# The last mixture-of-experts layer: plain scatter into a two-part table in place of an accumulating one

## The chip, the cores and the metric

One core of a Trainium2 chip runs one program, a chain of graph and feed-forward layers over 3,125 nodes with 256 features each, all in float32. The metric is the device time of one execution in microseconds, the median over runs.

## What is computed

Only the last of the eight layers is touched. Its input `x` (3125 x 256, the residual stream) is normalised to `n`, and the layer is, cut from the reference:

```
gate_logits = n @ gate_w + gate_b                 # 16 experts
topk_vals, topk_idx = top_k(gate_logits, 2)
topk_w = softmax(topk_vals)
h = relu(n @ w1[e] + b1[e]); expert_out = h @ w2[e] + b2[e]     # 256 -> 512 -> 256
moe = topk_w[0] * expert_out[first] + topk_w[1] * expert_out[second]
y = n + moe
x = x + (y - mean(y)) / sqrt(var(y) + eps) * gamma + beta
```

Each node has two results, one for each choice of expert, so there are 6,250 gated rows of 256 numbers to bring back to their nodes.

## The kernel before

**Layout.** Nodes lie in SBUF as 125 partitions by 25 tiles (`P` = 125, `NT` = 25); `x` and `y` are two such arrays (`y` holds `n`, in rows 258 words wide called `wide`: 256 features, then the node's number plus one, then the gate). `quads()` cuts the 25 tiles into six groups of four and one of one.

**Sending (`send_to_experts`, phase `L3f_send`).** DVE works out a slot for each node and choice. POOL then scatters the tagged rows by indirect DMA (L1658, 25 for the first choice, 25 for the second, 125 rows each) into `tagged_rows_by_expert`, sorted by expert and padded to tiles of 256 rows: 40 tiles, 10,240 slots for 6,250 rows. Between the two rounds DVE writes the second gates into `wide` (L1628) once the first 25 scatters have landed, and POOL waits for that. Beside it SP copies `y` into a DRAM table `rows_and_results` (L1588, 3,125 KB), which is where the results are later added.

**Experts (`run_experts`, phase `L3f`).** A loop over the 40 tiles. SP loads, for tile t: the first weights and their bias column (L1725, L1728; 512 KB and 2 KB), the next tile's rows (L1716), and, after DVE has written the results of tile t-2 (`written`), the second weights and bias (L1739, L1741). That wait stands in SP's program order ahead of the first weights of tile t+1. PE does for tile t the first product (L1773), the transposes of tile t+1 (L1757) and the second product of tile t-1 (L1784). ACT applies the ReLU (L1827) and copies the transposes (L1819). DVE reads tag and gate of a tile (L1887 to L1892: `node_at` is the node's row, or one of 256 spare rows for padding), and turns the product into the gated result (L1902 adds the bias, L1904 multiplies by the gate and raises `written`). POOL adds the two halves of the tile's results to the table with two indirect DMAs that accumulate (L1866, 128 rows of 1 KB each). As an accumulate reads and then writes, POOL waits before each tile until all adds of the tile before have landed (`tags.added`). DVE waits for `tags.added` before it takes a result buffer again (two buffers) or a tag buffer again (four).

**Last norm (`last_norm`, phase `L3f_last`).** SP loads the table back over `y`, seven loads by quad (L2014), gamma (L2016) behind the first, and then, in the same program order, stores the output by quad (L2020) when DVE has raised `ready`. DVE takes statistics of a quad (`row_statistics`, L1226 and seven small operations at L1233 to L1239) and then normalises the quad before it (L1987, L1989, L1992, L1993).

**Blanking.** Much earlier, in `degrees`, SP writes zeros into the tables in 14 pieces spread over the phase (L878); one piece is the 256 spare rows of `rows_and_results`.

Of the kernel before, what the change touches and what calls it, by code (L numbers as in the profile page):

```python
# [15 lines left out]
N = 3125  # L16
# [1528 lines left out]
class Tags:  # L1545


    def __init__(self, nc, ctx, a, wide, gates, totals, x, beta):
        self.pads, self.pads_i = a.take(2), a.take(2, dtype=I32)
        self.wide, self.gates, self.totals, self.x, self.beta = wide, gates, totals, x, beta  # L1550
        self.sent = ctx.enter_context(nc.semaphore("tagged_rows_sent"))
        self.added = ctx.enter_context(nc.semaphore("tagged_results_added"))


def send_to_experts(nc, name, c, a, y, one, two, slots, expert_of, table, numbering=None, tags=None):
# [14 lines left out]
    with Phase(nc, name) as ph:  # L1570
        step, counted, ready, set_ = (ph.sem(x) for x in ("dve_step", "counted", "slots_ready", "constants_set"))
        totals = ph.sem("totals_ready")
        kept, beta_loaded, gates_set = (ph.sem(x) for x in ("rows_kept", "beta_loaded", "gates_set"))
        sent = c["pool_dma"]
# [9 lines left out]
        if tags is not None:  # L1584
            @block.sync
            def _(sp):
                sp.dma_start(tags.beta[0], tags.beta[1].unsqueeze(0).to_broadcast([P, D])).then_inc(beta_loaded, 16)
                sp.dma_start(tags.totals[1:N + 1, :].rearrange("(t p) d -> p t d", p=P), y).then_inc(kept, 16)  # L1588
                sp.wait_ge(kept, 16)

        @block.vector
        def _(dve):
# [32 lines left out]
            if tags is not None:  # L1625
                st.done(dve.tensor_copy(tags.pads, tags.pads_i))
                dve.wait_ge(tags.sent, 16 * NT)
                dve.tensor_copy(tags.wide[:, :, D + 1], tags.gates[1]).then_inc(gates_set, 1)  # L1628
                dve.wait_ge(beta_loaded, 16)
                st.then(tt(tags.x, tags.x, across(tags.beta[0], NT), ALU.add))  # L1630
# [13 lines left out]
        def _(pool):  # L1644
# [5 lines left out]
            if tags is not None:  # L1650
                pool.iota(tags.pads_i, pattern=[[LANES, 2]], base=N + 1, channel_multiplier=1).then_inc(set_, 1)
            pool.wait_ge(ready, 1)
# [19 lines left out]
def run_experts(nc, name, c, a, table, expert_of, hidden, last, out_table, func, beside=None, numbering=None, tags=None):  # L1672
# [20 lines left out]
    with Phase(nc, name) as ph:  # L1693
# [164 lines left out]
        if tags is not None:  # L1858
            @block.gpsimd
            def _(pool):  # L1860
                def add(t, h, waits=True):
                    pool.wait_ge(written, t + 3)
                    if waits:
                        pool.wait_ge(tags.added, t * 32)
                    for s in range(2):
                        pool.indirect_dma_start(  # L1866
                            tags.totals, bass.IndirectOffsetOnAxis(ap=node_at[t % 4][:, s:s + 1].bitcast(U32), axis=0),
                            res[h][:, s, :], None, compute_op=ALU.add).then_inc(tags.added, 16)

                for t in range(tiles):  # L1870
                    add(t, t % 2, t > 0)
                pool.wait_ge(tags.added, 32 * tiles)

        @block.vector
        def _(dve):
# [3 lines left out]
            if tags is not None:  # L1879
                dve.sem_inc(read, 1)  # L1880

                def tag(t):
                    h, r = t % 2, t % 4
                    if t >= 4:
                        dve.wait_ge(tags.added, (t - 3) * 32)
                    dve.wait_ge(rows[h], t // 2 * 16 + 16)
                    dve.tensor_scalar(pad[r], xs[h][:, :, D], 0.5, None, ALU.is_lt).then_inc(step, 1)  # L1887
                    dve.tensor_copy(gate[r], xs[h][:, :, D + 1]).then_inc(step, 1)
                    dve.wait_ge(step, t * 4 + 2)
                    dve.tensor_tensor(pad[r], pad[r], tags.pads, ALU.mult).then_inc(step, 1)  # L1890
                    dve.wait_ge(step, t * 4 + 3)
                    dve.tensor_tensor(node_at[r], pad[r], xs[h][:, :, D], ALU.add).then_inc(step, 1)  # L1892
                    dve.wait_ge(step, t * 4 + 4)
                    dve.sem_inc(read, 1)

                def gated(t):
                    h = t % 2
                    dve.wait_ge(last_weights[h], t // 2 * 32 + 32)
                    dve.wait_ge(last_done, t + 3)
                    if t >= 2:  # L1900
                        dve.wait_ge(tags.added, (t - 1) * 32)
                    dve.tensor_tensor(res[h], ps_o[:, h, :, :], across(bl_sb[h], 2), ALU.add).then_inc(biased, 1)  # L1902
                    dve.wait_ge(biased, t + 1)
                    dve.tensor_tensor(res[h], res[h], over(gate[t % 4], D), ALU.mult).then_inc(written, 1)  # L1904

                tag(0)
                tag(1)
                for t in range(tiles):
                    if t + 2 < tiles:
                        tag(t + 2)  # L1910
                    gated(t)
                return
# [54 lines left out]

def last_norm(nc, name, a, totals, x, y, gamma, out):

    stats = a.take(NT, 6, rows=P)  # L1970
    mean, root, spare = (a.take(NT, rows=P) for _ in range(3))
    g = a.take(D, rows=P)
    with Phase(nc, name) as ph:
        loaded, step, asked, rooted, ready, stored = (
            ph.sem(s) for s in ("loaded", "dve_step", "root_asked", "root_ready", "quad_ready", "stored"))
# [4 lines left out]
        def _(dve):  # L1980
# [14 lines left out]
            for q, (first, n) in enumerate(quads()):  # L1995
                dve.wait_ge(summed[q], 16)
                row_statistics(dve, st, y, stats, mean, root, spare, range(first, first + n)).then_inc(asked, 1)
# [13 lines left out]
        def _(sp):  # L2011
            of = totals[1:N + 1, :].rearrange("(t p) d -> p t d", p=P)
            for q, (t, n) in enumerate(quads()):
                sp.dma_start(y[:, t:t + n, :], of[:, t:t + n, :]).then_inc(summed[q], 16)  # L2014
                if q == 0:
# [704 lines left out]
def residual_layers(nc, w, out):  # L2720
# [12 lines left out]
    tagged_rows = dram("tagged_rows_by_expert", (PAIR_ROWS, D + 2))  # L2733
    totals = dram("rows_and_results", (N + 1 + 2 * LANES, D))
    pair_results = dram("results_by_expert", (PAIR_ROWS, D))

    with ExitStack() as ctx:
# [5 lines left out]
        def node(at, rows=P):  # L2743
# [34 lines left out]
        degrees(nc, "degrees", c, Arena(arena, TMP_AT, EARLY_AT), edges, degree, chain, clears[2], all_clear[2],  # L2778
                [lanes(pair_rows), lanes(tagged_rows), lanes(totals[N + 1:N + 1 + 2 * LANES, :]), lanes(starts_table)], [ends])
        dense_sum(nc, "L0g_sum", c, tmp(), adjacent, y, features=yt, own=eps1, beside=(chain_w, 26))  # L2780
# [24 lines left out]
        def sparse_experts(name, e, a, spare, one, two, w_one, w_two, target, hidden, last_layer, func,  # L2805
# [11 lines left out]
            if tags:  # L2817
# [98 lines left out]
        beta = a.take(D, rows=P)  # L2916
        tags = Tags(nc, ctx, a, wide, (w_one, w_two), totals, x, (beta, w["L3_ffn_beta"]))
        sparse_experts("L3f", 16, a, Arena(arena, LATER_AT, YT_AT), one, two, w_one, w_two, y,
                       [(w["L3_ffn_w1"], w["L3_ffn_b1"])], (w["L3_ffn_w2"], w["L3_ffn_b2"]), ACT.Relu, tags=tags)
        last_norm(nc, "L3f_last", a, totals, x, y, w["L3_ffn_gamma"], out)  # L2920


# [57 lines left out]
```

## Time and profile before

| | us |
|---|---|
| median of three runs | 4870.77 (4870.76, 4870.77, 4881.26) |
| the profiled execution | 4873.52, of it the span of instructions 4871.7 |
| sending: first scatter to end of the last | 4351 to 4440 |
| expert loop: first row load to the last accumulate's issue | 4442 to 4803 |
| last norm: first load to the end of the span | 4809.4 to 4871.7 |

The profile is one execution. A row of the groups gives busy time and what ended the idle time before it; a row of the stretches gives, for each engine, its busy time and number of instructions, then PE's granted clock, the mean busy share of the core's 16 DMA engines, and the rate. q1 is the queue that SP's DMAs go through, q0 the one of POOL's indirect DMAs.

### The profile page before, as it was taken

The page shows a single profiled execution, that of the slowest core. Times are in us where ns is not written, and L with a number is a line of the kernel's source. Part 1 is how long each engine was busy: PE and PEld are TensorE (multiplying, and loading weights), DVE is VectorE, ACT ScalarE, POOL GpSimd, SP SyncE. Part 2 cuts the span into 40 slices and gives each one's busy share as a digit, 9 for nine tenths or more (in the row PEclk, how much of TensorE's full clock was granted, in tenths as well). Part 3 has the DMA queues.
Part 4 walks back from the last instruction along what each step waited for, and adds up shares of the span by engine and source line. Part 5 has one row for each costly group of instructions (what it writes and reads, how often), then busy time and mean ns, then how long its engine had stood idle before and what let it go on. Part 6 is the DMA issues. An engine that isn't in the chain of part 4 may idle for free. (4 is left out here: it accounts for less than half of the span.)

```text
span 4871.7 us, 42278 instructions
## 1 busy us (share of the span) xinstructions
PE 3438.3 (71%) x14988; PEld 2405.9 (49%) x14988; DVE 1969.5 (40%) x3764; ACT 675.7 (14%) x1219; POOL 2605.0 (53%) x1958
## 2 busy tenths in 40 slices
PE   3534000798889718679998998899999539944883
PEld 3423000344334517558856444788555328843772
DVE  8977000232334576540185850335221273331224
ACT  0000000001445403200022001000233210001221
POOL 2887888566667566367650036784677600024331
PEclk9999999999999859879999999999999769967996
DMA  8223554452221228644201430244212114415884
GB/s 334 1 13 97 153 158 94 140 146 49 18 18 1 34 56 213 163 131 148 88 19 65 149 117 14 80 148 139 34 37 51 38 68 166 147 51 132 199 198 118
DMA packets 412206, 490.41 MB, mean 101 GB/s; under 512 B 226130, under 2 KB 343122, under 8 KB 400268
## 3 DMA queue, kind: packets, MB, share of 16 engines
q1 hardware_dynamic: 208414, 346.73, 22.0%
q0 software_dynamic: 175488, 38.05, 10.6%
q10 hardware_dynamic: 28136, 103.44, 5.5%
q8 instruction: 100, 1.64, 0.1%
q14 instruction: 68, 0.56, 0.0%
HBM read 340.10 MB, written 147.69 MB: 100 GB/s over the span
## 5 line engine op out<-in xcount | busy, mean ns | idle before, releaser
L375 POOL DMA_INDIRECT attention_edges_by_digit<-arena x562 | 616.1, 1096 | 567.1 <-DVEq L368 338.4
L735 POOL DMA_INDIRECT edge_weights<-arena x392 | 656.6, 1675 | 374.0 <-DMA edge_weights<-arena 209.0
L735 POOL DMA_INDIRECT edge_counts<-arena x392 | 628.7, 1604 | 225.4 <-issue 135.7
L1055 DVE TENSOR_TENSOR arena<-arena 128x2500 f32<-128x2500 uint16 (+2 forms) x128 | 346.0, 2703 | 596.6 <-PE L0g_sum_sum L990 183.0
L990 PE MATMUL L0g_sum_sum<-arena 125*128 125x500 f32 (+1 forms) x700 | 267.0, 542 | 414.9 <-DVE arena L1055 414.9
L1418 PE MATMUL L0g_mlp_out<-arena 128*128 128x500 f32 (+1 forms) x1008 | 385.3, 545 | 55.8 <-DVE arena L1372 43.3
L990 PEld LDWEIGHTS L0g_sum_sum<-arena 125*128 125x128 f32 x700 | 125.4, 191 | 552.1 <-DVE arena L1055 415.0
L2520 POOL DMA_INDIRECT arena<-gat_src_rows,arena x282 | 272.9, 968 | 141.1 <-issue 141.1
L1418 PEld LDWEIGHTS L0g_mlp_out<-arena 128*128 128x128 f32 x1008 | 182.0, 192 | 259.0 <-issue 246.4
L994 PE MATMUL L2g_sum_sum<-arena 125*125 125x256 f32 x1250 | 272.1, 381 | 12.7 <-DVE arena L1055 12.7
L994 PE MATMUL L1g_sum_sum<-arena 125*125 125x256 f32 x1250 | 273.0, 382 | 10.1 <-DMA arena<-edge_weights 10.1
L994 PE MATMUL L3g_sum_sum<-arena 125*125 125x256 f32 x1250 | 272.3, 381 | 10.4 <-DVE arena L1055 10.4
L990 PE MATMUL L2g_sum_sum<-arena 125*128 125x500 f32 (+1 forms) x700 | 265.7, 541 | 12.3 <-DVE arena L1055 12.3
L994 PEld LDWEIGHTS L2g_sum_sum<-arena 125*125 125x125 f32 x1250 | 236.0, 189 | 48.8 <-DVE arena L1055 13.1
L994 PEld LDWEIGHTS L1g_sum_sum<-arena 125*125 125x125 f32 x1250 | 236.6, 189 | 46.5 <-DMA arena<-edge_weights 10.5
L994 PEld LDWEIGHTS L3g_sum_sum<-arena 125*125 125x125 f32 x1250 | 236.1, 189 | 46.5 <-DVE arena L1055 10.8
L1866 POOL DMA_INDIRECT rows_and_results<-arena x80 | 124.3, 1554 | 240.6 <-DMA rows_and_results<-arena 121.0
L1645 POOL IOTA arena<- 1x30 int32 (+1 forms) x2 | 0.3, 154 | 452.0 <-ACTq L141 447.8
L820 DVE TENSOR_TENSOR arena<-equal_t,arena 128x2048 bf16<-128x2048 f32 x98 | 223.9, 2285 | 6.0 <-DVE arena L838 5.1
L2350 PE MATMUL L2f_gat_sums_out<-arena 128*125 128x256 f32 x800 | 203.2, 396 | 0.0
L990 PEld LDWEIGHTS L2g_sum_sum<-arena 125*128 125x128 f32 x700 | 125.1, 191 | 152.1 <-issue 137.7
L1773 PE MATMUL L3f_h<-arena 128*128 128x256 f32 x640 | 153.9, 394 | 41.5 <-DMA arena<-in_L_ffn_b 40.6
(452 smaller groups left out, 5262.7 us busy)
## 6 DMA issues: line engine op xcount, KB each, us to landing
arena<-edge_counts SPq DMA_DIRECT2D x240, 625.0 KB, 5.0
arena<-in_L_ffn_w SPq DMA_DIRECT2D x84, 512.0 KB, 4.4
edge_weights<-arena ACTq DMA_DIRECT2D x25, 1562.5 KB, 5.4
edge_counts<-arena ACTq DMA_DIRECT2D x24, 1562.5 KB, 34.4
arena<-edge_weights SPq DMA_DIRECT2D x30, 1250.0 KB, 5.6
arena<-in_L_ffn_expert_w SPq DMA_DIRECT2D x90, 256.0 KB
arena<-tagged_rows_by_expert SPq DMA_DIRECT2D x40, 258.0 KB, 5.2
tagged_rows_by_expert<-arena SPq DMA_DIRECT2D x6, 1562.5 KB
```

What stands on the lines that cost most here:

```text
L375: pool.indirect_dma_start(table, bass.IndirectOffsetOnAxis(ap=self.slot[k][:, t:t + 1].bitcast(U32), axis=0), self.rec[k][:, t:t + 1], Non ...
L735: pool.indirect_dma_start(self.tables[k], bass.IndirectOffsetOnAxis(ap=self.idx[:, t:t + 1].bitcast(U32), axis=0), self.val[:, t:t + 1], N ...
L820: tt(eq[:, h, 0:WIN * WIN * LANES].rearrange("p (t f) -> p t f", t=WIN), across(ps_t[:, h, :], WIN), over(edges.idx_f[:, w * WIN:w * WIN + ...
L990: last = pe.matmul(ps[:, h, m, 0:cols], rows[:, s, m * LANES:(m + 1) * LANES], now[0:P, at:at + cols], start=start, stop=stop)
L994: last = pe.matmul(ps[0:P, h, j, 0:D], now[0:P, at + j * P:at + (j + 1) * P], rows[:, s, :], start=start, stop=stop)
L1055: dve.tensor_tensor(cells[:, k % n_f, 0:w], raw[:, k % n_raw, 0, 0:w], raw[:, k % n_raw, 1, 0:w], ALU.add).then_inc(converted, 1)
L1418: last = pe.matmul(ps[:, fo, 0:cols], w[:, k, fo * LANES:(fo + 1) * LANES], rhs[:, k, at:at + cols], start=(i == 0), stop=(i == len(parts) ...
L1645: pool.iota(index_i, pattern=[[1, tiles]], base=0, channel_multiplier=0).then_inc(set_, 1)
L1773: done = pe.matmul(ps_h[s][:, m, 0:PAIR_TILE], w_sb[s][h][:, k, m * LANES:(m + 1) * LANES], of[:, k, :], start=(k == 0), stop=(k == ins[s] ...
L1866: pool.indirect_dma_start(tags.totals, bass.IndirectOffsetOnAxis(ap=node_at[t % 4][:, s:s + 1].bitcast(U32), axis=0), res[h][:, s, :], Non ...
L2350: last = pe.matmul(out, self.h[:, g % 2, m, j * P:(j + 1) * P], self.w2[x % 2][:, m, :], start=False, stop=(m == self.m - 1))
L2520: pool.indirect_dma_start(to, None, table, bass.IndirectOffsetOnAxis(ap=at.bitcast(U32), axis=0))\
```

## The change

The accumulating scatter becomes a plain one into a table `results_by_node` with a row for each node and choice (rows 1 to 3125 for the first choice, 3126 to 6250 for the second) and, behind these, a spare row for every padded slot. The copy of `y` into the table goes away, as does the blanking of the spare rows. POOL no longer waits between tiles; DVE waits only for the scatters of the tile that used the same buffer. The last norm loads both parts of the table, into two buffers of their own, and DVE adds them to `y`, tile by tile, before the statistics.

```diff
@@ class Tags @@
-        self.added = ctx.enter_context(nc.semaphore("tagged_results_added"))
+        self.added = [ctx.enter_context(nc.semaphore(f"tagged_results_sent{h}")) for h in range(2)]
@@ send_to_experts @@
-                sp.dma_start(tags.totals[1:N + 1, :].rearrange("(t p) d -> p t d", p=P), y).then_inc(kept, 16)
-                sp.wait_ge(kept, 16)
...
-                dve.tensor_copy(tags.wide[:, :, D + 1], tags.gates[1]).then_inc(gates_set, 1)
+                st.done(dve.tensor_scalar_add(tags.wide[:, :, D], tags.wide[:, :, D], float(N)))
+                st.then(dve.tensor_copy(tags.wide[:, :, D + 1], tags.gates[1]))
+                dve.sem_inc(gates_set, 1)
...
-                pool.iota(tags.pads_i, pattern=[[LANES, 2]], base=N + 1, channel_multiplier=1).then_inc(set_, 1)
+                pool.iota(tags.pads_i, pattern=[[LANES, 2]], base=2 * N + 1, channel_multiplier=1).then_inc(set_, 1)
@@ run_experts, POOL @@
-                def add(t, h, waits=True):
+                for t in range(tiles):
+                    h = t % 2
                     pool.wait_ge(written, t + 3)
-                    if waits:
-                        pool.wait_ge(tags.added, t * 32)
                     for s in range(2):
                         pool.indirect_dma_start(
-                            tags.totals, bass.IndirectOffsetOnAxis(ap=node_at[t % 4][:, s:s + 1].bitcast(U32), axis=0),
-                            res[h][:, s, :], None, compute_op=ALU.add).then_inc(tags.added, 16)
-
-                for t in range(tiles):
-                    add(t, t % 2, t > 0)
-                pool.wait_ge(tags.added, 32 * tiles)
+                            tags.results, bass.IndirectOffsetOnAxis(ap=node_at[t % 4][:, s:s + 1].bitcast(U32), axis=0),
+                            res[h][:, s, :], None).then_inc(tags.added[h], 16)
+                for h in range(2):
+                    pool.wait_ge(tags.added[h], 32 * turns)
@@ run_experts, DVE @@
-                        dve.wait_ge(tags.added, (t - 3) * 32)
+                        dve.wait_ge(tags.added[h], (t // 2 - 1) * 32)
...
-                    dve.tensor_tensor(pad[r], pad[r], tags.pads, ALU.mult).then_inc(step, 1)
+                    dve.scalar_tensor_tensor(pad[r], tags.pads, float(t * PAIR_TILE), pad[r], ALU.add, ALU.mult).then_inc(step, 1)
...
-                        dve.wait_ge(tags.added, (t - 1) * 32)
+                        dve.wait_ge(tags.added[h], t // 2 * 32)
@@ last_norm @@
+    results = [home, a.take(NT, D, rows=P)]
...
-                dve.wait_ge(summed[q], 16)
+                dve.wait_ge(summed[q], 32)
+                for i, of in enumerate(results):
+                    for t in range(first, first + n):
+                        if i:
+                            dve.wait_ge(added, 2 * first + t - first + 1)
+                        dve.tensor_tensor(y[:, t, :], y[:, t, :], of[:, t, :], ALU.add).then_inc(added, 1)
+                dve.wait_ge(added, 2 * (first + n))
...
-            of = totals[1:N + 1, :].rearrange("(t p) d -> p t d", p=P)
+            of = [totals[1 + i * N:1 + i * N + N, :].rearrange("(t p) d -> p t d", p=P) for i in range(2)]
             for q, (t, n) in enumerate(quads()):
-                sp.dma_start(y[:, t:t + n, :], of[:, t:t + n, :]).then_inc(summed[q], 16)
+                for i in range(2):
+                    sp.dma_start(results[i][:, t:t + n, :], of[i][:, t:t + n, :]).then_inc(summed[q], 16)
@@ residual_layers @@
-    totals = dram("rows_and_results", (N + 1 + 2 * LANES, D))
+    results = dram("results_by_node", (2 * N + 1 + pair_tiles(16) * PAIR_TILE, D))
...
-                [lanes(pair_rows), lanes(tagged_rows), lanes(totals[N + 1:N + 1 + 2 * LANES, :]), lanes(starts_table)], [ends])
+                [lanes(pair_rows), lanes(tagged_rows), lanes(starts_table)], [ends])
...
-        last_norm(nc, "L3f_last", a, totals, x, y, w["L3_ffn_gamma"], out)
+        last_norm(nc, "L3f_last", a, results, node(LATER_AT), x, y, w["L3_ffn_gamma"], out)
```

## Rows read from the trace of the kernel before

**Rows 1.** Stretches: sending, expert loop, last norm's loads, last norm's stores.
```profile
4391.00:4440.00 49.00, 0.00 (x0) 0.00 (x0) 6.54 (x1) 0.00 (x0) 36.02 (x25) 0.50 0.25 66
4464.00:4790.00 326.00, 286.86 (x1352) 242.29 (x1351) 70.64 (x220) 92.01 (x188) 118.12 (x76) 0.99 0.81 196
4823.00:4836.00 13.00, 0.00 (x0) 0.00 (x0) 12.31 (x36) 0.41 (x2) 0.00 (x0) 0.50 0.34 109
4841.00:4862.00 21.00, 0.00 (x0) 0.00 (x0) 19.89 (x55) 0.62 (x3) 0.00 (x0) 0.50 0.34 121
```

**Rows 2.** Waits of the expert loop, 4464 to 4790: in total, times, longest.
```profile
POOL rows_and_results L1866 <- DMA rows_and_results<-arena: 118.1, 21, 6.3
DVE arena L1902 <- DMA rows_and_results<-arena: 67.4, 12, 6.0
PE L3f_h L1773 <- DMA arena<-in_L_ffn_b: 39.0, 23, 2.4
```

**Rows 3.** Timeline of the expert loop: start, duration, what; two neighbouring tiles, and the ends.
```profile
4471.85 3.48 PE L1773 MATMUL L3f_h<-arena 128*128 128x256 f32 x10 [2.17 <-DMA arena<-in_L_ffn_b]
...
4498.87 0.69 DVE L1904 TENSOR_TENSOR arena<-arena 128x512 f32<-128x512 f32 x1
...
4501.79 3.63 PE L1784 MATMUL L3f_o<-arena 128*128 128x256 f32 x16
...
4502.21 0.37 SPq L1728 DMA_DIRECT2D arena<-in_L_ffn_b  x1
...
4505.52 0.69 DVE L1902 TENSOR_TENSOR arena<-L3f_o,arena 128x512 f32<-128x512 f32 x1 [5.42 <-DMA rows_and_results<-arena]
...
4507.19 3.73 PE L1773 MATMUL L3f_h<-arena 128*128 128x256 f32 x16 [1.76 <-DMA arena<-in_L_ffn_b]
...
4784.11 3.73 PE L1773 MATMUL L3f_h<-arena 128*128 128x256 f32 x16 [2.12 <-DMA arena<-in_L_ffn_b]
```

**Rows 4.** DMA queues, 4501.6 to 4507.2: packets, MB, share of 16 engines.
```profile
q1 hardware_dynamic: 1558, 1.27, 72.1%
q0 software_dynamic: 281, 0.26, 32.3%
```

**Rows 5.** DMA queues, POOL's alone: expert loop (4464 to 4790), then sending (4391 to 4440).
```profile
q0 software_dynamic: 10861, 9.90, 22.0%
...
q0 software_dynamic: 3200, 3.25, 25.1%
```

**Rows 6.** Groups by line on POOL: busy us, mean ns of one.
```profile
L1866 POOL DMA_INDIRECT rows_and_results<-arena x80 | 124.3, 1554 | 240.6 <-DMA rows_and_results<-arena 121.0 <-DVE arena L1904 102.0 <-issue 17.7
L375 POOL DMA_INDIRECT attention_edges_by_digit<-arena x562 | 616.1, 1096 | 567.1 <-DVEq L368 338.4 <-issue 210.8 <-SPq L141 12.6
```

**Rows 7.** Timeline of the last tile's results and of the start of the last norm.
```profile
4795.59 0.69 DVE L1904 TENSOR_TENSOR arena<-arena 128x512 f32<-128x512 f32 x1
...
4799.32 1.55 POOL L1866 DMA_INDIRECT rows_and_results<-arena  x1 [2.81 <-DMA rows_and_results<-arena]
4801.18 1.55 POOL L1866 DMA_INDIRECT rows_and_results<-arena  x1 [0.30 <-issue]
4809.44 0.33 SPq L2014 DMA_DIRECT2D arena<-rows_and_results  x1
...
4822.35 1.41 DVE L1226 BATCH_NORM_STATS2 arena<-arena 125x6 f32<-125x256 f32 x4 [3.42 <-DMA arena<-rows_and_results]
...
4829.09 1.40 DVE L1226 BATCH_NORM_STATS2 arena<-arena 125x6 f32<-125x256 f32 x4
...
4862.88 0.43 DVE L1993 TENSOR_TENSOR arena<-arena 125x256 f32<-125x256 f32 x1
```

**Rows 8.** Issue to landing: the last accumulates (from 4795 on), then the 50 scatters of L1658.
```profile
DMA to landing us min/median/max: 3.6/3.6/3.7
...
DMA to landing us min/median/max: 3.6/3.9/10.1
```

**Rows 9.** Timeline of sending: DVE sets the second gates.
```profile
4390.64 0.19 DVE L1628 COPY arena<-arena 125x25 f32<-125x25 f32 x1 [37.40 <-DMA tagged_rows_by_expert<-arena]
```

More of the change, by code:

```diff
@@ L1545, with __init__ @@
 class Tags:
-    def __init__(self, nc, ctx, a, wide, gates, totals, x, beta):
+    def __init__(self, nc, ctx, a, wide, gates, results, x, beta):
         self.pads, self.pads_i = a.take(2), a.take(2, dtype=I32)
-        self.wide, self.gates, self.totals, self.x, self.beta = wide, gates, totals, x, beta
+        self.wide, self.gates, self.results, self.x, self.beta = wide, gates, results, x, beta
         self.sent = ctx.enter_context(nc.semaphore("tagged_rows_sent"))
-        self.added = ctx.enter_context(nc.semaphore("tagged_results_added"))
+        self.added = [ctx.enter_context(nc.semaphore(f"tagged_results_sent{h}")) for h in range(2)]
 def send_to_experts(nc, name, c, a, y, one, two, slots, expert_of, table, numbering=None, tags=None):
@@ L1572, in send_to_experts @@
         totals = ph.sem("totals_ready")
-        kept, beta_loaded, gates_set = (ph.sem(x) for x in ("rows_kept", "beta_loaded", "gates_set"))
+        beta_loaded, gates_set = (ph.sem(x) for x in ("beta_loaded", "gates_set"))
         sent = c["pool_dma"]
@@ L1965, in finished, with last_norm @@
             self.fetched.finished(h, 2 * len(range(h, NT, RING)))
-def last_norm(nc, name, a, totals, x, y, gamma, out):
+def last_norm(nc, name, a, totals, home, x, y, gamma, out):
     stats = a.take(NT, 6, rows=P)
@@ L1972, in last_norm @@
     g = a.take(D, rows=P)
+    results = [home, a.take(NT, D, rows=P)]
     with Phase(nc, name) as ph:
+        added = ph.sem("results_added")
         loaded, step, asked, rooted, ready, stored = (
@@ L2916, in residual_layers @@
         beta = a.take(D, rows=P)
-        tags = Tags(nc, ctx, a, wide, (w_one, w_two), totals, x, (beta, w["L3_ffn_beta"]))
+        tags = Tags(nc, ctx, a, wide, (w_one, w_two), results, x, (beta, w["L3_ffn_beta"]))
         sparse_experts("L3f", 16, a, Arena(arena, LATER_AT, YT_AT), one, two, w_one, w_two, y,
                        [(w["L3_ffn_w1"], w["L3_ffn_b1"])], (w["L3_ffn_w2"], w["L3_ffn_b2"]), ACT.Relu, tags=tags)
-        last_norm(nc, "L3f_last", a, totals, x, y, w["L3_ffn_gamma"], out)
+        last_norm(nc, "L3f_last", a, results, node(LATER_AT), x, y, w["L3_ffn_gamma"], out)
 def inverse(nc, name, degree, inv, first, c=None, inv_row=None):
```

## The prediction

> **What bounds the kernel now.** The layer has three stages, and each has another limit. I read the stretches first [rows 1], to see which engine or which transfer is full in each, then the waits of the expert loop [rows 2], then its timeline [rows 3].
>
> In the **last norm** nothing computes but DVE, yet DVE isn't the limit that matters most. While the table is loaded the DMA engines show a busy share of 0.34 and 109 GB/s, and while the output is stored 0.34 and 121 GB/s, without a gap [rows 1]. A share that stands still at a third while the queue is never empty is the ceiling of this stream, not spare room. Loads and stores go through SP's one program, loads first: some 3.3 MB of loads at 109 GB/s, then 3.2 MB of stores at 121 GB/s, make 30 + 26 = 56 us of the 62 us between the first load and the end. DVE ends its last operation at 4863.3 [rows 7], 8 us before the end of the span; the stores still draining close it. Here the Trainium skill speaks (DMA: Bandwidth & Descriptors, "Why a DMA increments its semaphore by 16 and not by 1"): a DMA runs on the largest number of engines up to 16 that divides the slowest dimension, which for 125 partitions is 5. By that rule 5/16 = 0.31 is full, and the trace agrees with its 0.34.
>
> In the **expert loop** two rows look as if the adds bounded it: POOL waits 118.1 us for landed adds and DVE 67.4 us [rows 2]. The timeline says otherwise. The second product starts at 4501.79 and takes 3.63, so it ends at 4505.42, and DVE's L1902 starts at 4505.52 [rows 3]. I find the same 0.1 us in all 40 tiles. The add had landed just before; nobody waits for it on the path. What PE does wait for is the first weights, 39.0 us in 23 waits [rows 2], nearly all on every second tile. Their chain is: DVE raises `written` at 4499.56, SP issues the second weights, then the first weights and their bias at 4502.21, which PE takes at 4507.19 [rows 3]. The landing takes 5 us because the DMA engines are full then: q1 has 72.1% and q0, the adds, 32.3% of that stretch [rows 4]. The sum passes 100%, and 281 packets of adds lie in it. From the first to the last of 36 tiles, which are the outer rows of the timeline [rows 3], the loop takes 312.3 us, 17.35 a pair.
>
> **The change, part by part.**
>
> *Twice the loads in the last norm.* 3125 more rows of 1 KB, 3.2 MB, on a stream that is already full. At 109 GB/s they cost 29.4 us; at the 121 of the stores 26.4 us [rows 1]. I take 29.4, since the loads run beside DVE as now. Here a rule of the skill gives another sum. By the same page ("Anatomy of one DMA") the data moves at 436 GB/s, and the load would cost an estimated 7.3 us and hide in DVE's time. The row measures a quarter of that rate for just this stream, and I go by the row.
>
> *Fifty additions on DVE.* One of 125x256 takes 0.43 us, as the last L1993 does [rows 7], with the step between 0.45, so 3.6 us a quad. A quad now takes 4829.09 - 4822.35 = 6.74 us [rows 7]; it will take 10.4. Does that pass the stream? The second quad's two parts arrive after 2.1 MB, about 4830.5; from there five steps of 10.4 and the short end bring DVE's last operation to about 4891. The stream's loads end near 4870 and its stores near 4898, and quad 5, ready at about 4889, meets a backlog of 2 us. So the additions cost nothing beyond the stream. If the stream were faster they would be late next: DVE at 4891 and about 3 us for a last small store, 4894, which is 22 us after the 4871.7 of now. As the two limits lie that close, a bubble of up to 2 us is in the range.
>
> *No wait between the tiles' scatters.* On the path this is worth nothing in the loop (above). At the end it is worth something: the last tile is written at 4796.28, but its adds start at 4799.32 and 4801.18 [rows 7] and land 3.6 us after issue [rows 8]. Plain, the first starts at 4796.56. A plain scatter of 128 rows, if of one word each, keeps POOL 1.10 us against 1.55 for an add [rows 6]. So, with the 0.30 between two, the second starts at about 4798.0 and lands 3.9 us later [rows 8], at 4801.9 in place of 4804.8: a gain of 3 us (2 to 4).
>
> *Plain packets in place of accumulating ones.* Share times stretch times 16, over the packets: an add packet holds an engine 0.220 x 326 x 16 / 10861 = 106 ns, a plain one of the sending stage 0.251 x 49 x 16 / 3200 = 61 ns [rows 5]. The difference, over 256 rows on 16 engines, is 0.71 us a tile. It comes off a stretch in which the engines are full and PE waits at its end [rows 4], so I take all of it, once a pair: 18 pairs, 12.7 us (0.71 x 18). The bounds are far apart. Below, POOL will issue both scatters right after `written`, where 21 times now it waits for the tile before [rows 2], so they stand more squarely ahead of the weights; I let that leave 3 us. Above, the stretch could shrink by more than packet time, since an add also reads; I let that give 22 us, over half of PE's 39.0.
>
> *Small things.* The copy of `y` runs from the start of sending, 29 us at the stream's 109 GB/s [rows 1], inside the 90 us that POOL's issues set, and if that cover were gone it would gain those 29: as it is, nothing. DVE's extra addition before the second gates lies on POOL's wait [rows 9] and costs 0.2 us. The new tag operation replaces one of the same size. The spare-row piece is one of 14 in a phase that POOL sets: nothing.
>
> **The sum:** + 29.4 - 3.0 - 12.7 + 0.2 = + 13.9, rounded to + 14. Against the profiled execution of 4873.5 that is 4887.5; against the median of the runs, 2.7 us lower, 4885. A measurement of this kernel tells about 0.3%, 14.6 us, from no change, so the likeliest case stands on that bound.
>
> **The rivals.**
>
> *Slower, plainly:* the weights land no earlier, since the scatters move forward into their stretch. It needs the 45 ns a packet (106 less 61) to be made up by the earlier start. The sum is then 29.4 + 0.2 - 3.0 - 3 = + 23.6, or 4894. For it: both scatters will be issued within 3 us of `written`. Against it: already 281 of the packets lie in the full stretch, so little can be added.
>
> *Faster:* the adds bound the loop after all, as [rows 2] suggest, or the stretch is so freed that PE never waits. Its price is all 39.0 us of PE's waits: 29.4 + 0.2 - 3.0 - 39.0 = - 12.4, 4858. To come out faster by more than the bound it needs in addition that the loads cost a few us less. It decides from 0.1 us between PE's end and L1902 in any tile; there is none. To pay for the last norm alone, 26 us must be won, twice my own estimate.
>
> *The stream isn't full:* loads and additions overlap better and DVE sets the end. The end is then the 4894 worked out above, 22 us later than now in place of 29.4: 22 + 0.2 - 3.0 - 12.7 = + 6.5, or 4877. Against it: the share of 0.34 doesn't rise even where no store and hardly any addition is under way.
>
> **How the numbers follow.** Forecast 0.55, slower rival 0.2, the stream not full 0.15, faster rival 0.1. The forecast's own range is 4875 to 4893: 5 to 22 us won in the loop, 26 to 31 us lost at the end. Half of it and all of the slower rival lie above the bound, half of the faster rival below the lower one. The range 4868 to 4897 leaves out the faster rival and the top of the slower one. Chances: faster 0.05, same 0.43, slower 0.52.
>
> **What would show it.** In the changed profile: first load of the last norm to the end near 91 us, its DMA share flat at 0.34 throughout; DVE idle between the first quads, busy after; q0 near 61 ns a packet in the loop; a pair of tiles at 16.6 us in place of 17.35; the first load 3 us closer to the last L1904. I am wrong if the last norm grows by much less than 26 us, if the pair doesn't change, or if the first load's distance from the last L1904 stays at 13.9 us.

## The result and the profile after

The changed kernel takes 4899.39 us in the median of ten runs (4884.19 to 4913.19), the kernel before 4873.19 beside it (4862.60 to 4884.54): ratio 1.005, 95% interval 1.0032 to 1.0067, that is 16 to 33 us slower, with 24 in the middle. The forecast was + 14 in a range of - 3 to + 26: the sign was right, the size too small, and the median lies 2 us over the upper end of 4897. The difference of 24 alone would lie inside the range; the kernel before itself stood 2.4 us higher in these runs than in the three of the forecast. Ratios leave out single executions over 1.5% above the fastest of their kernel; there was one, of best_before (4899 us).

Single executions of either kernel vary by 20 us and more, but not in the stages that the change touches. The start of the last layer alone (SP's load of `beta`, L1587) lies anywhere between 4331 and 4356 us over the traces of this study, by work that is the same in every kernel but for the blanking of a few tables. So I read each trace by stages, counted from the layer's own first instructions.

| us | before | changed | difference | forecast |
|---|---|---|---|---|
| sending: load of `beta` to the first row load | 100.8 | 101.9 | + 1.1 | + 0.2 |
| loop: first row load to the last written result | 354.7 | 349.3 | - 5.4 | - 12.7 |
| end of the loop: last written result to the first load of the norm | 13.2 | 11.0 | - 2.1 | - 3.0 |
| last norm: first load to the end of the span | 62.3 | 87.1 | + 24.8 | + 29.4 |
| sum | | | + 18.4 | + 13.9 |

The spans differ by 4890.8 - 4871.7 = 19.1; the 0.7 that is left lies ahead of the layer. Of the loop's 5.4, some 1.7 are no work of the change either: PE's clock fell once more in the trace of before. The table of loops below takes that out. The last norm first, since it decides the sign. These are its stretches in the changed kernel (engines' busy time, then PE's granted clock, DMA share, GB/s), the last of them in the stores:

```profile
4823.00:4836.00 13.00, 0.00 (x0) 0.00 (x0) 10.77 (x31) 0.21 (x1) 0.00 (x0) 0.50 0.34 116
4865.00:4880.00 15.00, 0.00 (x0) 0.00 (x0) 14.13 (x41) 0.41 (x2) 0.00 (x0) 0.50 0.34 121
```

The share is flat at the 0.34 of [rows 1], and the loads run at 116 GB/s where the old ones ran at 109. The timeline of the same stage, SP's queue, DVE's additions for the second quad and its last operation:

```profile
4803.72 1.06 SPq L2020 DMA_DIRECT2D arena<-results_by_node  x2
...
4809.17 47.40 SPq L2020 DMA_DIRECT2D arena<-results_by_node  x12
...
4824.86 2.78 DVE L2000 TENSOR_TENSOR arena<-arena 125x256 f32<-125x256 f32 x8 [4.63 <-DMA arena<-results_by_node]
...
4856.61 26.77 SPq L2026 DMA_DIRECT2D out<-arena  x7
...
4880.41 0.43 DVE L1992 TENSOR_TENSOR arena<-arena 125x256 f32<-125x256 f32 x1
```

SP can issue its last load only at 4856.6, 53 us after the first, since each issue takes some 4 us (47.40 for 12) behind loads that haven't drained; only then do the stores start. DVE waits for the second quad, then runs without a wait and is done at 4880.8, 10 us before the end. Eight additions take 2.78 us, 0.35 apiece where I had put 0.45.

The loop, as [rows 2, 3, 4, 5] showed it before: the waits (4464 to 4785), the timeline of one tile and the first and last of the 36, the queues in the stretch from SP's first weights to PE's start on them (4502.9 to 4508.5), and POOL's queue over the loop.

```profile
POOL results_by_node L1865 <- DVE arena L1901: 258.5, 38, 25.6
...
PE L3f_h L1773 <- DMA arena<-in_L_ffn_b: 35.3, 25, 2.4
```
```profile
4472.90 1.73 PE L1773 MATMUL L3f_h<-arena 128*128 128x256 f32 x4 [2.17 <-DMA arena<-in_L_ffn_b]
...
4499.82 0.69 DVE L1901 TENSOR_TENSOR arena<-arena 128x512 f32<-128x512 f32 x1
...
4500.79 0.96 POOL L1865 DMA_INDIRECT results_by_node<-arena  x1 [7.19 <-DVE arena L1901]
...
4503.16 0.37 SPq L1728 DMA_DIRECT2D arena<-in_L_ffn_b  x1
...
4508.43 0.91 PE L1773 MATMUL L3f_h<-arena 128*128 128x256 f32 x3 [2.06 <-DMA arena<-in_L_ffn_b]
...
4780.52 3.73 PE L1773 MATMUL L3f_h<-arena 128*128 128x256 f32 x16 [1.77 <-DMA arena<-in_L_ffn_b]
```
```profile
q1 hardware_dynamic: 1674, 1.38, 78.2%
q0 software_dynamic: 96, 0.26, 11.8%
```
```profile
q0 software_dynamic: 3646, 9.96, 7.8%
```

POOL's waits for landed transfers are gone, and its queue holds the engines for 7.8% of the loop in place of 22.0, with 3646 packets for as many bytes as 10861 carried [rows 5]. That frees 2.5 us of all 16 engines for each pair of tiles (0.220 x 17.35 - 0.078 x 17.09), more than the 1.4 of my estimate and the 0.7 of it that I credited. It isn't freed as I reckoned: a plain packet holds an engine 110 ns (0.078 x 321 x 16 / 3646) and not 61, but a tile has 96 of them and not 256. Yet the bias that PE waits for is issued at 4503.16 and used at 4508.43, 5.3 us later, where it took 5.0 [rows 3], and PE still waits 35.3 us. The 36 tiles take 4780.52 - 4472.90 = 307.6 us, 17.09 a pair against 17.35. The engines got free, and the weights came hardly earlier: over the loop (4464 to 4770) the bias lands 4.8 us after its issue in the median, where it took 4.9.

### The profile page after: what moved, and what is told of

Its sections match the earlier page's. It is cut to its first block and busy times, and to the rows that moved or that the text cites. A ratio compares the mean times of both kernels' runs of the same rounds, so it can differ in the third digit from the quotient of the medians.

```text
span 4890.8 us, 42295 instructions
## 1 busy us (share of the span) xinstructions
PE 3431.9 (70%) x14988; PEld 2400.6 (49%) x14988; DVE 1987.4 (41%) x3815; ACT 675.5 (14%) x1219; POOL 2558.9 (52%) x1958
## 5 line engine op out<-in xcount | busy, mean ns | idle before, releaser
L1865 POOL DMA_INDIRECT results_by_node<-arena x80 | 77.0, 962 | 278.6 <-DVE arena L1901 266.4
```

What stands on the lines that cost most here:

```text
L1865: pool.indirect_dma_start(tags.results, bass.IndirectOffsetOnAxis(ap=node_at[t % 4][:, s:s + 1].bitcast(U32), axis=0), res[h][:, s, :], No ...
```

## The experiments

**Each half alone.** Two kernels split the change: the sending and the loop of the changed kernel with the old last norm, and the old loop with the new last norm.

```diff
# loop_alone: last norm as before
-                    sp.dma_start(results[i][:, t:t + n, :], of[i][:, t:t + n, :]).then_inc(summed[q], 16)   # for i in range(2)
+                sp.dma_start(results[0][:, t:t + n, :], of[0][:, t:t + n, :]).then_inc(summed[q], 16)       # results[0] is y
# norm_alone: both loads from the one table
+            of = [totals[1:N + 1, :].rearrange("(t p) d -> p t d", p=P) for i in range(2)]
```

> The sending, the expert loop and the end of the loop as changed (plain scatter, no wait between tiles, no copy of y); the last norm as before: one load of each quad over y, no additions (so the second choices' results and the normalised rows are left out of the sum). Theory A (plain packets free the DMA engines for the weights, as predicted): the loop from first row load to the last written result is 12 us shorter than before's 354.7, the whole kernel 15 us faster. Theory B (what the profile of the changed kernel shows: the landing of the weights is set by their own queue, not by the scatter's share): the loop is only 5 to 6 us shorter, the end of the loop 2 us, the whole 6 to 8 us faster. Theory C (the loop's gain in that one profile was chance): loop within 2 us of before.

> The sending and the expert loop as before (accumulating adds, with their wait); the last norm as changed, with both its loads taken from the one table, and 50 additions (so the sums are not the layer's). Theory A (the stream of 125-partition transfers is full): from the first load to the end of the span 87 us as in the changed kernel against 62.3 before, a quarter of it more, the whole 25 us slower, with the DMA share flat at 0.34. Rival (DVE sets it): 22 us, with DVE's last operation within 3 us of the end.

loop_alone: ratio 0.9986 (0.9973 to 0.9999), 7 us faster; loop 351.8, its end 11.0, last norm 62.0. norm_alone: ratio 1.0049 (1.0031 to 1.0066), 24 us slower; loop 354.7, its end 13.3, last norm 87.6 with DVE's last operation at 77.2. Stage by stage the halves don't act on each other. Theory A holds for the norm, and for the loop theory A falls: B's total is borne out, but the loop in this trace is only 2.9 us shorter than before.

**Stream or DVE.** The changed kernel with half the loads and all the additions.

```diff
-    results = [home, a.take(NT, D, rows=P)]
+    results = [home, home]          # and one load a quad
```

> The changed kernel with only the first part of the table loaded, and that one added twice (the second choices' results are left out): 50 additions, half the loads. If the stream alone sets the last norm: first load to the end of the span falls from 87 us to about 62. If DVE is as near as I worked out (10 us before the stream's end): it falls only to about 80, with DVE's last operation about 76 us after the first load, for the additions then have nothing to hide behind.

```profile
4865.36 0.42 DVE L1992 TENSOR_TENSOR arena<-arena 125x256 f32<-125x256 f32 x1
```

The last norm takes 76.8 us: 10 less than with both loads, 15 more than with neither. DVE is done 68.8 us after the first load (at 4796.96), against 53.9 before. So the stream set the end, as predicted, but the additions stood right behind it: alone they would cost 15 of the 25 us. I had put 22 for that case.

**What holds the stream.** The old kernel with every transfer of the last norm cut by partitions.

```diff
-                sp.dma_start(y[:, t:t + n, :], of[:, t:t + n, :]).then_inc(summed[q], 16)
+                for lo, hi in ((0, 112), (112, P)):
+                    sp.dma_start(y[lo:hi, t:t + n, :], of[lo:hi, t:t + n, :]).then_inc(summed[q], 16)     # the stores alike
```

> The kernel before, with each load and store of the last norm cut in two by partitions, 112 and 13, and nothing else. If the 125 partitions hold the stream at a third of the engines, the loads run at two to three times the 109 GB/s, DVE becomes the bound, and first load to the end of the span falls from 62.3 to 52 to 55 us, the whole by 8 to 10 us. If the ceiling of 110 to 121 GB/s is one of the memory or of one queue: 62 us as before.

```profile
4821.00:4826.00 5.00, 0.00 (x0) 0.00 (x0) 0.90 (x3) 0.73 (x1) 0.00 (x0) 0.50 0.69 167
4826.00:4831.00 5.00, 0.00 (x0) 0.00 (x0) 3.25 (x14) 0.21 (x1) 0.00 (x0) 0.50 1.09 253
```
```profile
4821.73 8.56 SPq L2018 DMA_DIRECT2D arena<-rows_and_results  x12
```

SP issues the loads in 9.9 us (4820.4 to 4830.3) in place of the 27 of before. The share is 0.69 near their start and 1.09 in the 5 us behind it, at 253 GB/s, 2.3 times the 109 of before, and the last norm takes 54.0 us. So the ceiling of a third wasn't one of the memory or of the queue; it went with the cut of the 125 partitions. (That it is the 112 and not just a cut in two that does it, no run separates.) That is the rule of the Trainium skill named in the prediction (DMA: Bandwidth & Descriptors, "Why a DMA increments its semaphore by 16 and not by 1"): 125 partitions go on 5 engines, 112 on 16, 13 on 13. The trace agrees as far as it goes: 0.34 where 5 of 16 is 0.31, and over three times that with the cut. The whole came to 0.9988 (0.9974 to 1.0001), too little to tell alone, though the 8.3 us of the stage are there.

The same cut in the changed kernel:

> The changed kernel with each load and store of the last norm cut in two by partitions, 112 and 13. With that cut the kernel before came to 54.0 us in the last norm, DVE's last operation at 49.9. Here DVE has 50 additions more, at the 0.35 us apiece that its trace shows, 17.4 us: last operation at 67, the last norm 71 us against 87. The doubled loads then cost nothing, the additions all of the 17.

Last norm 73.4, DVE's last operation at 69.6; ratio to the kernel before 1.0022 (1.0007 to 1.0038). As expected but for 2 us: with the stream opened, the additions cost 19.5 us over the 54.0 of the same cut without them, close to the 17.4 that DVE takes for them.

**What a scatter costs the loop.** Since the freed engines gave next to nothing, I took the scatters out altogether, and put the old wait back.

```diff
# no_scatter
-                        pool.indirect_dma_start(tags.results, ..., res[h][:, s, :], None).then_inc(tags.added[h], 16)
# plain_wait
+                    if t > 0:
+                        pool.wait_ge(tags.added[1 - h], (t + 1) // 2 * 32)
```

> The changed kernel with the 80 scatters of the loop left out, and the waits on them; the last norm loads another table of the same shape (so no result reaches the output). If the weights' landing is bound by what shares the DMA engines with them, the scatter's remaining 7.8% of the engines (0.66 us a tile) comes off again, and first row load to the last written result falls from 349 to 352 us to about 338. If the landing is set by SP's own queue: no change, 348 to 352, and the first bias still lands 4.8 us after its issue.

> The changed kernel with the wait between tiles put back: POOL scatters a tile only when the scatters of the tile before have landed. Predicted: the wait is worth nothing in the loop, so first row load to the last written result stays at 349 us as in the changed kernel, and only the end of the loop grows, by 1 to 3 us. Rival (the wait was what the loop gained from): 354 to 355 us.

Without scatters the loop takes 338.3 us, so contention is real: it is 11 to 13.5 us shorter than with the plain ones and 14 to 16 shorter than with the accumulating ones. That the first figure matches the expected one is no proof of its reasoning, since the accumulating ones hold three times the engine time for 3 us more. And with the wait put back the loop takes 353.9, the rival's figure. That looks as if the wait "that nobody waits for" was what the loop gained from. But two rows of plain_wait speak against it: POOL was held for landed scatters only 6 times, where it was 20 times before, and PE's clock fell three times in that loop.

```profile
POOL results_by_node L1867 <- DMA results_by_node<-arena: 34.4, 6, 6.0
```
```profile
4607.44 5.41 PE L1773 MATMUL L3f_h<-arena 128*128 128x256 f32 x16 [1.90 <-DMA arena<-in_L_ffn_b]
```
```profile
4607.80:4611.10 3.30, 3.30 (x9) 2.67 (x8) 0.77 (x4) 0.58 (x2) 1.63 (x2) 0.50 0.69 214
```

**Dips of the clock.** For 3.4 us the granted clock is 0.50, which is the 1.2 GHz level, and one first product takes 5.41 us where it takes 3.73 at 1.00 (2.4 GHz): 1.7 us more. Each such dip stands at a first product for which PE had just waited 1.8 to 2.9 us, so the next weights' chain starts that much later. The kernel before has two dips in one trace and one in another, so a single trace can't credit them to a change. (A loop with longer waits may well get more of them; no run shows that.) The table further down gives the loop as measured and, as an estimate, less 1.7 us for each dip. So read, plain_wait takes 348.8 where the plain loops without the wait take 347.5 to 348.4: the wait costs about 1 us with plain scatters, not the 5 that the rival says.

Two runs asked whether the last, small part of SP's queue, or the moment of the scatter, sets the landing.

```diff
# bias_pieces
-                        sp.dma_start(b_sb[s][h], b[bass.ds(ex, 1), :].rearrange("e (m p) -> p (e m)", p=LANES))
+                        sp.dma_start(b_sb[s][h], b[bass.ds(ex, 1), :].rearrange("e (p m) -> p (e m)", p=LANES))
# late_scatter
+                    if h == 0 and t + 3 < tiles:
+                        pool.wait_ge(multiplied[0], (t + 5) * units + 1)
```

> The changed kernel with the first bias read in pieces of four words a partition instead of one word (128 pieces for 512, so the biases stand in another order). If the landing that PE waits for is set by SP's own queue, whose last part is these 512 small pieces: it shortens from 4.8 us by 0.5 to 1 us, and the loop from 350 us by 18 times that, to 332 to 341. If it is a fixed latency: no change.

> The changed kernel with every even tile's two scatters held back until PE has begun the first product three tiles on, which is when the weights that PE waited for have landed; odd tiles' scatters as in the changed kernel. Without scatters the loop took 338.3 us, with them 349 to 352, with the accumulating ones, half of them starting 2 us late, 354.7. If it is the moment that costs (the plain scatters stand right ahead of the first weights that PE waits for): the loop falls to 340 to 345. If each scatter costs the same wherever it stands: 349 to 352.

bias_pieces: 351.2 us, as measured no change. But this trace has four dips; less these it is 344.4, some 3.5 us shorter than the same loop otherwise (347.9), and the bias lands 4.6 us after its issue, where it takes 4.8. So the 512 small pieces are a small part of the landing, 0.2 us where I expected 0.5 to 1, and not nothing.

late_scatter: 357.3 us, longer and not shorter. That run doesn't test the moment cleanly, for DVE now waits for the scatters ahead of reading a tag, and gets to a finished product late:

```profile
DVE arena L1886 <- DMA results_by_node<-arena: 140.2, 17, 9.1
```
```profile
4526.87 0.69 DVE L1901 TENSOR_TENSOR arena<-L3f_o,arena 128x512 f32<-128x512 f32 x1 [0.24 <-DVE arena L1891]
...
4535.65 5.14 PE L1773 MATMUL L3f_h<-arena 128*128 128x256 f32 x16 [2.91 <-DMA arena<-in_L_ffn_b]
```

PE ended that product at 4525.37, and DVE started 1.5 us later in place of 0.1. This happens in 14 of the 40 tiles, by 0.5 to 2.0 us. It is on the path, since SP's weights stand behind `written`: PE's next wait is 1.8 to 3.1 us behind each of these 14, and 1.3 to 1.4 us behind the five in the same place of a pair that were on time. The 14 come to 15.3 us. What the run was meant to show, it shows in the landing: with half of the scatters held back the bias lands in 4.4 us (4464 to 4770), near the 4.2 of the loop without any, where the changed kernel takes 4.8. Less DVE's 15.3 and the four dips (6.5 us, since one is shorter), 357.3 becomes 335.5, an estimate that stands 1 us from no_scatter's 336.6. So the moment does seem to count: by this estimate, scatters that don't stand ahead of the weights that PE waits for cost about nothing. A run that holds them back without holding DVE wasn't made.

The changed kernel once more, to see what its stages vary by:

> The changed kernel once more, to see what its stages vary by. Last norm 87 to 88 us, end of the loop 11.0 us; loop 349 to 352, since the one trace of it gave 349.3 and two kernels with the same loop gave 351.6 and 351.8. A loop of 345 or 355 would mean that the differences between 349 and 355 can't be told apart in single traces.

Loop 349.4, its end 11.0, last norm 87.4, sending 101.7.

**Kind, number or bytes.** Four more.

```diff
# add_no_wait (table blanked before)
-                            res[h][:, s, :], None).then_inc(tags.added[h], 16)
+                            res[h][:, s, :], None, compute_op=ALU.add).then_inc(tags.added[h], 16)
# half_rows
-                    for s in range(2):
+                    for s in range(1):
# quarter_bytes
-                            res[h][:, s, :], None).then_inc(tags.added[h], 16)
+                            res[h][:, s, 0:D // 4], None).then_inc(tags.added[h], 16)
```

> The changed kernel with accumulating scatters (into its own table with a row for each node and choice, blanked before), and still no wait between tiles: the packets of before at the moments of the changed kernel. If the kind of packet costs and the old wait only spread it out of the way: the loop grows from 350 to 357 to 362 us. If the kind costs nothing on the path: 349 to 352, and what the changed kernel gained was the wait's.

> The changed kernel with only the first of the two scatters of each tile (half of the results are left out, and the last norm loads another table). Without scatters the loop took 338.3 us, with both 350.7 on average. If the cost goes with bytes or with rows: 344 to 345. If only the second one stands in the way of the weights: 339 to 341. If the first: 349 to 350.

> The changed kernel with both scatters, of the first 64 of each row's 256 words (three quarters of the results are left out, and the last norm loads another table): as many rows, a quarter of the bytes. If the cost goes with bytes: 341 to 342. If it goes with the number of rows and of DMAs: 349 to 352.

> The kernel before once more. Loop 354 to 355 us as in two of the three traces with its loop, or 352 as in the third; the last norm 62.3 and the end of the loop 13.2 us, which don't vary by more than 0.3.

Both half_rows and quarter_bytes leave out part of the results and load another table in the last norm; quarter_bytes also addresses its table in rows of 64 words. The loop in all traces that keep its order of work, in us; the landing is the median from the bias's issue (4464 to 4770):

| scatters of the loop | loop | dips | loop less 1.7 a dip | landing | q0's share |
|---|---|---|---|---|---|
| accumulating, with the wait (before, before_again, norm_alone, split_before) | 354.7, 353.7, 354.7, 351.9 | 2, 1, 2, 1 | 351.3, 352.0, 351.3, 350.2 | 4.9 to 5.0 | 22% |
| plain, with the wait (plain_wait) | 353.9 | 3 | 348.8 | 4.8 | 7.8% |
| accumulating, without the wait (add_no_wait) | 348.8 | 0 | 348.8 | 4.8 | 23% |
| plain, without the wait (changed, after_again, loop_alone, one_load, split_after) | 349.3, 349.4, 351.8, 351.6, 350.9 | 1, 1, 2, 2, 2 | 347.6, 347.7, 348.4, 348.2, 347.5 | 4.7 to 4.8 | 7.8% |
| plain, half of the rows (half_rows) | 343.6 | 1 | 341.9 | 4.6 | 3.9% |
| plain, a quarter of the bytes (quarter_bytes) | 337.5 | 0 | 337.5 | 4.3 | 2.1% |
| none (no_scatter) | 338.3 | 1 | 336.6 | 4.2 | 0 |

POOL's queue in add_no_wait (4464 to 4770):

```profile
q0 software_dynamic: 10368, 9.44, 23.3%
```

As measured, the groups with and without the wait touch (351.9 and 351.8). Less the dips they part: 351.2 on average, 348.8, 348.8, 347.9. So the kind of packet is worth 0.9 us without the wait and 2.4 with it, and the wait 0.9 with plain scatters and 2.4 with accumulating ones; together 3.3 us. Each of these steps rests on a single trace on one side or on both, in groups that still spread by 1 to 2 us. With three times the engine share of plain ones, accumulating packets cost at most a fifth of what I forecast. What the scatters themselves cost is 11 us with all of the bytes, 5 with half, 1 with a quarter in as many rows: not the number of rows, then. And it is the landing of the bias that carries it: 0.6 us more than without scatters, once a pair, is 11 us over 18 pairs.

**A version that beats both.** PE's wait in the loop comes from an issue that stands behind `written` in SP's order. Moving it ahead, with the partition cut, gives for the kernel before and for the changed one:

```diff
+                if tags is not None:
+                    if more:
+                        load_first(t + 1, 1 - h)      # first weights and bias of the next tile
+                    ex = sp.value_load(expert_of[0:1, bass.ds(t, 1)], min_val=0, max_val=e - 1)
                 sp.wait_ge(last_done, t + 1)
                 sp.wait_ge(written, t + 1)
```

> The kernel before with that cut, and with SP's order in the loop changed: the first weights and bias of tile t+1 are issued before SP waits for the written results of tile t-2, not behind that wait. If PE's waits in the loop come from the issue standing behind that wait, they all go: a pair of tiles falls from 17.3 to about 15.0 us, first row load to last written result from 354.7 to about 316, and the whole kernel is 45 to 50 us faster than before. If the landing is then late because more transfers share the engines at once: a gain of 10 to 20 us in the loop.

> The changed kernel with that cut and with SP's order in the loop changed as in the faster version of the kernel before: the loop at the pace of PE, 305 us (a pair 14.75) as there, since neither sort of scatter is then on the path; end of the loop 11 to 12.5 us against 14.5; last norm 71 us against 53.8. So it stays about 15 us behind the same version of the kernel before, and ahead of the unchanged kernel before by 35 to 45 us (ratio 0.991 to 0.993).

The former: ratio 0.9889 (0.9867 to 0.9911), 54 us faster than the kernel before; loop 305.0, last norm 53.8. The latter: 0.9928 (0.9908 to 0.9948), 35 us faster; loop 304.7, its end 11.0 against 14.5, last norm 73.5. Its loop is full of PE (stretch of the former):

```profile
4460.00:4730.00 270.00, 270.00 (x1320) 236.25 (x1319) 70.15 (x216) 89.64 (x183) 113.68 (x74) 1.00 0.96 230
```

The loop came out 11 us shorter than the 316 expected, since no wait of PE was left at all. 270.00 us of matmul in 270.00, the granted clock 1.00, which is the 2.4 GHz level, and the DMA share at 0.96. Both scatters are off the path then, the wait between tiles too, and the plain table costs its 20 us in the last norm for 3.5 at the end of the loop.

## Why the prediction was right or wrong

- *Twice the loads, + 29.4.* Right in kind: the stream of 125 partitions was full, the stores closed the span, DVE ended 10 us earlier. The measured 24.8 to 25.4 is less. Part of that is the rate: I took the old loads' 109 GB/s, and the new ones ran at 116 (27.6 us). The stores' rate, my lower bound of 26.4, was the nearer one; the last 1 to 2 us no row explains. The prediction's other sum for these loads, 7.3 us from a rate of 436 GB/s, is out by more than three: the stream reached 121.
- *Fifty additions, nothing.* Right, and closer to the edge than the sum says: 0.35 us each and not 0.45, and 15 us if the loads hadn't hidden them (one_load), 20 with the loads opened (split_after).
- *No wait between the tiles, nothing in the loop, 3 us at its end.* Nearly right. DVE did start 0.1 us after PE in all 40 tiles, and does after the change. Less the dips, the wait is worth 0.9 us with plain scatters and 2.4 with accumulating ones, one trace each, by a path that neither the semaphores nor a run here shows. At the end of the loop I put 3.0 and it was 2.1.
- *Plain packets for accumulating ones, - 12.7.* **This is the step that failed.** I took packet time on the engines for the price of the landing. The kind of packet turned out to be worth 0.9 to 2.4 us, and kind and wait together 3.3. More engine time was freed than I had reckoned (2.5 us a pair against the 0.71 credited), and the landing that PE waits for still went only from 4.9 or 5.0 us to 4.8. The rows held a warning: the shares of [rows 4] pass 100%, and in split_before SP's queue alone reads 1.09. Packet times that overlap like this are not time that one transfer takes from another. What the loop pays for is the scatters that are under way beside the weights, 11 us, and these the change keeps: fewer bytes lower it, and so, by the estimate from late_scatter, does a later moment. By which resource the bytes act, no run here shows.
- *Small things, + 0.2.* Sending takes 101.7 to 101.9 in every kernel with the change there, against 100.8, 100.9, 101.3, 101.4 and 101.3 with the old one: 0.3 to 1.1 us more. Nothing of the removed copy came back, as predicted.
- *The rivals.* The "slower, plainly" one, + 23.6, is nearest the ratio's + 24, partly by luck: it leaves the loop 3 us, and 3.3 is what it gained, but not for the rival's reason. Starting the scatters earlier ate up nothing; without the wait the loop is shorter, not longer. The faster rival fell: loop_alone has all that the change gives the loop and its end, and it is 7 us. The third fell too, for the stream was full; its 22 us for DVE alone were 15.

One sum of the prediction is off in itself: the parts given for the forecast's own range (5 to 22 us won in the loop, 26 to 31 lost, 3 at the end of the loop) make 4872 to 4894 and not 4875 to 4893.

The stages sum to about + 19 to + 21 (sending 0.8, loop - 3 to - 5, its end - 2.1, last norm + 25.1). The ratio's middle is 24, its interval reaches down to 16; the rest of 3 to 5 isn't in any stage of the layer that I can point at. With 3.3 us in place of 12.7, and 25 in place of 29.4, the sum of the forecast comes to + 19.

## What to carry to other kernels

A DMA share that stood still at a third while its queue was never empty was a ceiling of the transfer's shape: look at the partition count before adding bytes to such a stream, and cut it in two if the count divides badly. Before crediting a cheaper transfer with the engine time that it frees, find the transfer that the path waits for and ask when it was issued; here its place in SP's order was worth 47 us (351.9 to 305.0) and the scatters' kind 1 to 2. Before comparing two loops by a few us, count the dips of the clock in each trace. And when a run meant to move one thing gets slower, look whether it made another engine late: late_scatter held DVE, and its total said the opposite of its landing. And a new operation that hides behind a stream is only as cheap as the stream is slow.

## What the runs showed of the hardware that I had not expected

- The same rows, 256 a tile, went out in 10861 packets over the loop when accumulating and in 3646 when plain, with 22.0% and 7.8% of the engines; the accumulating ones' extra share cost the loop 1 to 2 us in 350.
- The DMA share can pass 1: 1.09 at 253 GB/s with SP's queue alone at work. It is a sum of packet times, and these overlap.
- PE's granted clock fell to 0.50 for 3.4 us at a time in the loops of 14 of the 18 traces (behind their first 15 us), one to four times, each time at a product for which PE had waited 1.8 to 2.9 us; each cost 1.7 us (5.41 us in place of 3.73).
- Scatters ahead of a load stretch its landing by their bytes: 4.8 us with 256 KB a tile, 4.6 with half, 4.3 with a quarter, 4.2 with none.
- An indirect DMA of 128 rows of 1 KB kept POOL 0.96 us plain, 1.55 accumulating.
- Eight additions of 125x256 in a row take 2.78 us, less than eight times the 0.43 that a lone one shows: each still shows 0.42, but they start 0.34 apart, so a run of them is priced from a merged row.
